# Attention and the next pair's scores moved directly behind the seventh product, with half of the values after them

### What is the reference?

```python
for layer in (0, 1):
    qkv = x @ Wqkv + bqkv                      # q, k, v per head
    s = q @ k.T / sqrt(32)                     # per graph and head, 64 x 64
    s = where(adj + eye > 0, s, finfo.min)
    y = softmax(s) @ v
    x = layernorm(x + y @ Wproj + bproj)
```

### Which lines change?

The order of the engines' queues. On TensorE a slot of seven products becomes: A11, S3, S2, A12, transposes, S1, first half of the values, S4, A22, attention of the last pair, scores of the next pair, second half of the values, projection of the last pair. The attention's output moves from banks of its own to the upper halves of the two banks that hold the chain and the diff, so that the attention waits until this round's chain and diff have been read. ScalarE runs a pair's exponentials ahead of saving A11; VectorE runs the next pair's shift at the end of a slot, and the residual of the pair before last at its head.

```diff
-        def attended_banks(k):
-            return acc[:, 0:2, 0:2 * P] if drained(k) else att[:, 0:2, 0:2 * P]
+        turned_banks, attended_banks = att[:, 2:4, :], acc[:, 0:2, HALF:2 * HALF]
...
             def attend(pair, k):   # now attend(pair)
                 pe.wait_ge(v_saved, pair + 1)
                 pe.wait_ge(probsT_saved, pair + 1).then_inc(attend_begun, 1)
+                rounds = min(pair + 2 + PAIRS, ALL_PAIRS)
+                if plain((rounds - 1) // PAIRS):
+                    pe.wait_ge(plain_saved, 2 * plain_rounds(rounds))
+                else:
+                    pe.wait_ge(chain_saved, 4 * chained(rounds))
+                    pe.wait_ge(diff_done, 2 * chained(rounds))
...
+            def attend_and_score(pair):
+                if pair > 0:
+                    attend(pair - 1)
+                if pair + 1 < ALL_PAIRS:
+                    scores((pair + 1) // PAIRS, (pair + 1) % PAIRS)
...
             def slot(k, p):          # TensorE
-                scores(k, p)
...
                 elif within:
-                    for e in (A11, A12, S2, S3, S1):
+                    for e in (A11, S3, S2, A12):
                         product(r, e)
-                    if pair > 0:
-                        transpose_probs(pair - 1, k)
-                    values(group + within[0], 0)
-                    product(r, S4)
-                    if pair > 0:
-                        attend(pair - 1, k)
-                    values(group + within[0], 1)
-                    product(r, A22)
+                    transpose_probs(pair - 1)
+                    product(r, S1)
...
+                if within:
+                    values(group + within[0], 0)
+                    if r is not None and not plain(k + 1):
+                        product(r, S4)
+                        product(r, A22)
+                attend_and_score(pair)
+                if within:
+                    values(group + within[0], 1)
+                if pair > 0:
+                    project(pair - 1)
...
             def slot(k, p):          # ScalarE
                 if seven:
                     save_chain(r, 0)
-                    split_next(p == 3, B11)
+                exponentials(pair)   # now ahead of save_chain(r, 0)
...
             def slot(k, p):          # VectorE
-                shift_scores(pair)
+                if pair >= 2:
+                    residual(pair - 2)
+                sum_probs(pair)
...
+                if pair > 0:
+                    split_y(pair - 1)
+                if (k, p) in LATE:
+                    split_pair(*LATE[k, p])
+                if pair + 1 < ALL_PAIRS:
+                    shift_scores(pair + 1)
...
-                if pair > 0:
-                    residual(pair - 1)
```

More of the change, by code:

```diff
@@ L67, in x_order @@
         return B11, B12, B21, B22
+    if group == 1:
+        return B11, B12, B21, B22
     if plain(group):
@@ L72, in x_order @@
         return T2, T3, T1, T4, B11, B21, B12, B22
-    return B11, B21, T2, T3, T1, B22, T4, B12
+    return B11, B21, T2, T3, T1, T4, B22, B12
 X_COUNT = {}
@@ L114 @@
         (STAGES + 1, 0): (1, 2, SUMMED), (STAGES + 1, 1): (1, 3, SUMMED)}
-SUMS_FIRST = {(0, 1): (0, 2), (0, 3): (0, 3), (STAGES + 1, 0): (1, 3)}
-SUMS_LAST = {(STAGES, 1): (1, 0), (STAGES, 2): (1, 1), (STAGES, 3): (1, 2)}
+SUMS = {(0, 1): (0, 2), (0, 2): (0, 3), (STAGES, 1): (1, 0), (STAGES, 2): (1, 1), (STAGES, 3): (1, 2), (STAGES + 1, 0): (1, 3)}
 MIX_SLOT = (2, 1)
@@ L583, in plain_product, with values @@
                     last.then_inc(plain_half, 1)
-            def values(v, half):
+            def values(v, half, kks=(0, 1)):
                 group, t = v // PAIRS, v % PAIRS
@@ L598, in values @@
                     pe.wait_ge(v_saved, v)
-                if half == 0 and v == PAIRS * (MIX_SLOT[0] + 1) + MIX_SLOT[1] + 1:
+                if v == PAIRS * (MIX_SLOT[0] + 1) + MIX_SLOT[1] + 1:
                     pe.wait_ge(bias_out_done, 2)
                 bank = first_v_bank(v) if v < PAIRS else acc[:, 2, :]
-                for kk in range(2):
+                for kk in kks:
                     for i, (xs, w) in enumerate(((x_hi, wvp_hi), (x_lo, wvp_hi), (x_hi, wvp_lo))):
@@ L608, in values @@
                                                 stop=(half == 1 and kk == 1 and i == 2))
-                if half == 1:
+                if half == 1 and kks[-1] == 1:
                     last.then_inc(v_ready, 1)
@@ L616, in scores @@
                     pe.wait_ge(v_saved, PAIRS)
-                if (k, p) == (0, 1):
-                    pe.wait_ge(masked_done, 1)
+                if PAIRS * k + p > 0:
+                    pe.wait_ge(masked_done, PAIRS * k + p)
                 if p == 0:
@@ L640, in scores, with transpose_probs @@
                 last.then_inc(scores_ready, 1)
-            def transpose_probs(pair, k):
+            def transpose_probs(pair):
                 pe.wait_ge(probs_done, pair + 1)
-                if not drained(k):
-                    pe.wait_ge(masked_done, pair + 2)
-                banks = turned_banks(k)
+                pe.wait_ge(masked_done, min(pair + 2, ALL_PAIRS))
+                banks = turned_banks
                 for t in range(8):
@@ L652, in transpose_probs, with attend @@
                 last.then_inc(probsT_ready, 1)
-            def attend(pair, k):
+            def attend(pair):
                 pe.wait_ge(v_saved, pair + 1)
                 pe.wait_ge(probsT_saved, pair + 1).then_inc(attend_begun, 1)
-                banks = attended_banks(k)
+                rounds = min(pair + 2 + PAIRS, ALL_PAIRS)
[4 more added lines that the diff above has]
+                    pe.wait_ge(diff_done, 2 * chained(rounds))
+                banks = attended_banks
                 for c in range(2):
@@ L713, in slot @@
                 group = PAIRS * (k if k == LAST else k + 1)
-                scores(k, p)
                 if r is None:
-                    transpose_probs(pair - 1, k)
-                    attend(pair - 1, k)
-                    for half in range(2 if within else 0):
-                        values(group + within[0], half)
+                    transpose_probs(pair - 1)
                 elif plain(k + 1):
@@ L722, in slot @@
                     plain_product(r, 0, 1)
-                    if not within:
-                        transpose_probs(pair - 1, k)
+                    if pair > 0:
+                        transpose_probs(pair - 1)
                     plain_product(r, 1, 0)
-                    if within:
-                        if pair > 0:
-                            transpose_probs(pair - 1, k)
-                        values(group + within[0], 0)
-                    if pair > 0:
-                        attend(pair - 1, k)
                     plain_product(r, 1, 1)
-                    if within:
-                        values(group + within[0], 1)
                 elif within:
-                    for e in (A11, A12, S2, S3, S1):
+                    for e in (A11, S3, S2, A12):
                         product(r, e)
-                    if pair > 0:
-                        transpose_probs(pair - 1, k)
-                    values(group + within[0], 0)
-                    product(r, S4)
-                    if pair > 0:
-                        attend(pair - 1, k)
-                    values(group + within[0], 1)
-                    product(r, A22)
+                    transpose_probs(pair - 1)
+                    product(r, S1)
                 else:
-                    for e in (A11, A12, S2, S3):
+                    for e in (A11, S3, S2, A12, S1):
                         product(r, e)
-                    transpose_probs(pair - 1, k)
-                    product(r, S1)
-                    attend(pair - 1, k)
+                    transpose_probs(pair - 1)
                     product(r, S4)
                     product(r, A22)
+                if within:
[8 more added lines that the diff above has]
+                    project(pair - 1)
                 if (k, p) == MIX_SLOT:
@@ L757, in slot @@
                     mix_bias(1, acc[:, 2, :])
-                if pair > 0:
-                    project(pair - 1)
                 for t in behind:
@@ L762, in slot @@
                         values(group + t, half)
+            scores(0, 0)
             for k in range(2 * STAGES):
@@ L766, in _ @@
                     slot(k, p)
-            transpose_probs(ALL_PAIRS - 1, LAST + 1)
-            attend(ALL_PAIRS - 1, LAST + 1)
+            transpose_probs(ALL_PAIRS - 1)
+            attend(ALL_PAIRS - 1)
             project(ALL_PAIRS - 1)
@@ L891, in save_values, with save_probsT @@
                 last.then_inc(v_saved, 1)
-            def save_probsT(pair, k):
+            def save_probsT(pair):
                 act.wait_ge(probsT_ready, pair + 1)
-                nc.scalar.activation(probsT[:].rearrange("t (b c) -> t b c", b=2), turned_banks(k),
```

(81 more changed lines are left out.)

### What did one profiled run look like?

The page is one execution under the profiler, slowest core; times in us unless marked ns, Lnnn a source line. Parts: engine busy times, 40 slices in busy tenths (PEclk is TensorE's granted clock), DMA queues, the critical chain, the costliest instruction groups (busy, mean ns, idle before and its releaser), DMA issues.

```text
span 1829.4 us, 58304 instructions
## 1 busy us (share of the span) xinstructions
PE 1781.3 (97%) x25572; PEld 1527.5 (84%) x25572; DVE 1456.7 (80%) x1965; ACT 899.8 (49%) x1689; POOL 814.7 (45%) x776
## 2 busy tenths in 40 slices
PE   7999999999999999999999999999999999999996
PEld 6678888888888888888777888888888888888885
DVE  4779887888887888887867878888878888878887
ACT  5444554555554555554444445544545544545532
POOL 2445543445543445532225545553445553435511
PEclk9999999999999999999999999999999999999999
DMA  9132212222112222122422322212222212222111
GB/s 219 37 82 59 72 52 65 59 71 60 48 54 66 59 67 64 44 58 60 121 72 65 76 60 64 60 40 62 71 60 59 65 37 65 68 63 59 48 42 42
DMA packets 124524, 118.63 MB, mean 65 GB/s; under 512 B 8816, under 2 KB 88688, under 8 KB 124272
## 3 DMA queue, kind: packets, MB, share of 16 engines
q1 hardware_dynamic: 123632, 113.85, 24.9%
q10 hardware_dynamic: 640, 1.05, 0.3%
HBM read 81.31 MB, written 33.55 MB: 63 GB/s over the span
## 4 chain that ended last, share of the span: by engine, by line
PE 93%; DVE 2%; ACT 2%; POOL 1%; issue 1%; DMA 0%; SPq 0%; POOLq 0%; ACTq 0%; DVEq 0%
PE acc L548 33%; PE acc L605 20%; PE acc L688 19%; PE att L650 6%; PE att L637 5%; PE att L667 5%; PE acc L577 4%; PE att L605 1%; DVE wqk_lo L1028 1%; ACT v_rows L890 1%; POOL x_in L1265 0%; ACT probsT L895 0%; ACT x_hi L851 0%; DMA x_in<-in_x 0%; DVE x_res L1099 0%
## 5 line engine op out<-in xcount | busy, mean ns | idle before, releaser
L548 PE MATMUL acc<-x_hi,wqk_hi 128*128 128x256 f32 x1568 | 474.2, 302 | 6.6 <-DVE x_res L1099 6.6
L876 ACT ACTIVATE partial<-acc,bias_qkv 128x256 f32<-128x256 f32 x336 | 159.8, 476 | 584.8 <-PE acc L548 584.8
L548 PE MATMUL acc<-x_lo,wqk_hi 128*128 128x256 f32 x1568 | 443.9, 283 | 0.0
L548 PE MATMUL acc<-x_hi,wqk_lo 128*128 128x256 f32 x1568 | 441.6, 282 | 0.0
L1236 POOL TENSOR_TENSOR var_eps<-mean_var,epsilon 128x1 f32<-128x1 f32 x128 | 24.7, 193 | 934.1 <-DVE mean_var L1105 934.1
L548 PEld LDWEIGHTS acc<-x_hi,wqk_hi 128*128 128x128 f32 x1568 | 296.1, 189 | 40.9 <-DVE wqk_lo L1028 6.7
L548 PEld LDWEIGHTS acc<-x_lo,wqk_hi 128*128 128x128 f32 x1568 | 296.4, 189 | 9.4
L548 PEld LDWEIGHTS acc<-x_hi,wqk_lo 128*128 128x128 f32 x1568 | 297.0, 189 | 0.0
L1099 DVE TENSOR_TENSOR x_res<-acc,x_res 128x512 f32<-128x512 f32 x128 | 88.3, 690 | 186.0 <-PE acc L688 185.7
L1079 DVE TENSOR_REDUCE row_sum<-probs 128x16 f32<-128x1024 f32 x128 | 155.2, 1213 | 82.4 <-ACT probs L901 82.1
L890 ACT ACTIVATE v_rows<-acc 64x256 f32<-64x256 f32 x496 | 187.9, 379 | 65.9 <-PE acc L605 61.5
(11 more groups left out here) (97 smaller groups left out, 3332.8 us busy)
## 6 DMA issues: line engine op xcount, KB each, us to landing
x_res<-in_x SPq DMA_DIRECT2D x64, 256.0 KB, 2.8
hidden<-x_res SPq DMA_DIRECT2D x64, 256.0 KB, 2.2
x_in<-hidden SPq DMA_DIRECT2D x64, 256.0 KB, 4.6
x_res<-hidden SPq DMA_DIRECT2D x64, 256.0 KB, 2.7
out<-x_res SPq DMA_DIRECT2D x64, 256.0 KB, 2.2
x_in<-in_x SPq DMA_DIRECT2D x60, 256.0 KB, 5.5
w_raw<-in_L_gnn_Wqkv SPq DMA_DIRECT2D x96, 64.0 KB, 2.0
w_raw<-in_L_gnn_Wqkv SPq DMA_DIRECT2D x16, 128.0 KB, 6.0
```

Of the source, the lines that this page charges most:

```text
L548: last = nc.tensor.matmul(bank, w[:, e, kk, P * j:P * (j + 1)], xs[:, e, kk, :], start=(e in (A11, A12, S3) and kk == 0 and i == 0), stop= ...
L876: nc.scalar.activation(partial[:, step, :], chain_bank, ACT.Identity, bias=bias).then_inc(chain_saved, 1)
```

### What were the times without the change?

| what | value |
| --- | --- |
| time, median of 3 runs | 1832.03 us (1830.66 to 1832.56) |
| profiled execution: time, span | 1831.23 us, 1829.4 us |
| TensorE busy (matmuls) | 1781.3 us, 97% |
| VectorE, ScalarE, GpSimd busy | 1456.7 us (80%), 899.8 us (49%), 814.7 us (45%) |
| share of TensorE in the chain that ended last | 93% |
| granted clock of TensorE | 0.995 |
| waits of TensorE on other engines, 600 to 1200 us | 10.1 us in all |
| start of scores, one slot and the next | 648.46 and 662.17 us |
| pieces of that slot in the chain | product 0.71, attention 0.79, scores 0.84, half of the values 1.40 to 1.59, projection 2.80 us |

### Faster or slower?

New time over old: 1.080, so slower.

The changed kernel takes 1977.25 us (median of 4 runs, 1975.31 to 1987.0), 1.080 times the kernel before (95% interval 1.076 to 1.083): slower by 145 us. The prediction of 1895 us had the direction, but its range ended at 1930 us.

The account below looks back on a forecast made before the run. TensorE, busy 97% of the span, was taken as the bound; 0.6 + 0.45 - 0.25 = 0.8 us a slot, 90 us over 112 slots, was lowered to 0.6 us, some 65 us with the other slots: 1895 us, range 1850 to 1930.

Parts of the forecast that it names:

- The wait ahead of attention: On TensorE, attention directly behind A22 must wait until VectorE has read A22's bank: 0.6 us lost per seven-product slot.
- The saving: On TensorE, 0.15 us from attention and scores standing together plus about 0.1 us from S1's lost short wait: 0.25 us.
- The second wait: At S2, exponentials ahead of saving A11 on ScalarE make S2 lose about 0.45 us more than its present wait.

### Why the prediction missed

The main causes of the 145 us are two. First, attention placed directly behind the seventh product (A22) waits until VectorE has read that product's bank. In the trace of the changed kernel TensorE is idle there 71.8 us in 112 slots, and A22 takes 1.56 us until attention starts instead of 0.71: 0.85 us a slot, some 95 us. With three of the values' matmuls moved into that gap, and nothing else, the kernel took 1896.53 us instead of 1977.25, 81 us less, though 28 slots still waited there. Second, attention and scores, 128 small matmuls behind that wait, outrun TensorE's instructions: 27 pauses, 45 us in the profiled run, with the lower clock behind most of them. The slots with a pause were together 74 us longer than as many without. These pauses stayed when the first cause was mostly taken away: of the 63 us then still left over the kernel before, 49 are what 22 slots with a pause were longer than as many others. Against both causes stands the new order's saving of 0.3 us a slot.

**The wait ahead of attention: right in mechanism, too small in size.** The prediction read it off another handover in the same trace, product to ScalarE's save to next product, with VectorE's 0.41 us put in: 0.78 us from last matmul to next, 0.6 us lost. Measured were 0.89 us, since attention began 0.15 us behind VectorE's end where the other handover showed 0.05, and 0.85 us lost, since A22's first matmul is held up too. Over 112 slots 67 us were forecast and some 95 measured.

**The saving: right.** It forecast 0.25 us per slot from small matmuls standing together and from a chained product's shorter wait. With the wait filled by three matmuls, slots that neither wait nor pause take 13.42 us against 13.71: 0.3 us. Standing together is 0.2 of it: with the other three matmuls put between attention and scores such a slot took 13.62. How much the chained product's wait gave was not measured by itself.

**The second wait: wrong, through a misreading of the diff.** The prediction said that exponentials now stand ahead of saving A11, so that S2 would lose 0.45 us more in every slot. The diff keeps the save of A11 in its place and puts the exponentials behind it. In the trace S2 starts 0.85 us after A11's last matmul in both kernels. This term, some 50 us over 112 slots, is nothing.

**The missing term: pauses and clock.** Nothing in the prediction has TensorE short of instructions or at a lower clock. The sum without the false term would have been 0.6 - 0.25 = 0.35 us per slot, about 1870 us; what the first wait was short by, some 28 us, and the slots with pauses, some 74 us in the profiled run, are about the rest. That the wrong term stood where this one was missing is luck, and it is why 1895 us came as near as it did. The kernel before shows no such cost to read off: one pause of 0.6 us of this kind in its whole trace, clock 0.995. What could have raised the question is that the change joined its two densest runs of instructions, 128 each in 0.8 us, and put a wait ahead of them.

The Trainium skill, "Runtime: NRT & Kernel Launch", section "Instruction fetch mechanics", says that an engine's instructions come in blocks of 16 KiB, 256 instructions, fetched over the engine's own DMA queue while it works on the ones before. The trace agrees: 203 packets of 16,384 bytes for 52,125 records of TensorE. The same section of the Trainium skill also has the fetch hidden because instructions are issued more slowly than they are filled in. Here the trace differs: 256 instructions went through in 1.6 us, and 25 times TensorE stopped ahead of the same place in 256, number 193, until 1.2 to 1.6 us after a packet's end.

**What stays open.** That the waits ahead of attention hold the request for instructions back fits all but two of the 89 slots counted in the changed kernel. It also fits that the packet moves with the semaphore: with half of the values between A22 and attention, the semaphore came up to 0.86 us ahead of attention instead of 0.12, and the packet started 0.4 us after attention's start instead of 1.1. And it explains why 128 small matmuls in a row did little harm in the kernel before (scores done twice: 82 us more for 64 x 128 more matmuls, 2.4 us of pauses in them). No run took those waits away alone. Attention's output in another part of the scores' banks, which would do that, was not tried: ScalarE would read a bank while TensorE writes the next scores into it.

### What carries over to other kernels?

Before putting a consumer directly behind a product, ask which bank it writes and who must still read it: a like handover in the trace gives a first size (here it came out a third short, 0.6 us for 0.85), and three matmuls of other work in the gap took 81 us off this kernel. Runs of very short matmuls also spend instructions, and the one that stood behind a wait here outran them; look for pauses of TensorE with no releaser, at a fixed place in 256 instructions, and for the clock behind them. Check each term of a sum against the order of the queue in the code, not against the diff's marks.

### What was not expected of the hardware?

A pause of 2 us cost more than itself: in the slot of the changed kernel from 795.63 to 813.77 us the next seven large matmuls followed one another in 0.4 to 0.6 us instead of 0.24. By the records of the clock, the changed kernel ran 137 us at the lower level, in 28 stretches, 16 of which begin within 2.5 us of a pause's end, on either side; the kernel before ran 20 us so, in 6. Of the 137 us, 82 lie in slots with a pause and 31 in slots with other waits than the one for A22's bank. The regular idle time of 0.61 us per slot did not lower the clock: 84 of the 85 slots with it alone show 1.00.
